# Expert blocks of 128 rows in place of 256 in a decoder layer with a routed feed-forward

**Profiler page.** One profiled execution on the slowest core, in us unless ns is written; L12 is line 12 of the kernel. 1 busy time (PEld: TensorE's weight loads), 2 busy tenths in 40 slices (PEclk: granted clock), 3 DMA queues, 4 the chain that ended last, 5 costly groups with the idle time before them and its releaser, 6 DMA issues. The chain is left out here.

```text
span 828.4 us, 20993 instructions
## 1 busy us (share of the span) xinstructions
PE 583.3 (70%) x7302; PEld 457.1 (55%) x7355; DVE 486.5 (59%) x1236; ACT 302.2 (36%) x595; POOL 364.9 (44%) x429
## 2 busy tenths in 40 slices
PE   2677679878878878888978985732029999999000
PEld 0445457656656656665666764522019999999000
DVE  5545587777777777787778779537002222222295
ACT  2050345344344344344435463311004444444033
POOL 6060341451451441441443334867723555455176
PEclk9996899989989989999999998575559999999555
DMA  3524652572562572463464206119924444443352
GB/s 120 98 92 105 148 150 71 114 166 72 98 167 71 98 167 78 91 168 98 78 159 119 36 26 151 45 36 201 119 64 135 134 146 134 145 136 105 109 151 63
DMA packets 133513, 92.43 MB, mean 112 GB/s; under 512 B 25688, under 2 KB 125016, under 8 KB 133432
## 3 DMA queue, kind: packets, MB, share of 16 engines
q1 hardware_dynamic: 128888, 81.90, 40.8%
q0 software_dynamic: 4544, 9.35, 4.0%
HBM read 52.23 MB, written 38.19 MB: 109 GB/s over the span
## 5 line engine op out<-in xcount | busy, mean ns | idle before, releaser
L698 ACT ACTIVATE probs<-bank 128x512 f32<-128x512 f32 (+1 forms) x256 | 150.8, 595 | 189.0 <-PE bank L580 186.8
L888 POOL TENSOR_SCALAR_AFFINE_SELECT probs<-probs 128x512 f32<-128x512 f32 x128 | 79.9, 636 | 137.3 <-ACT probs L698 137.0
L774 DVE TENSOR_REDUCE row_max_self<-bank 128x4 f32<-128x512 f32 x128 | 86.6, 687 | 76.6 <-PE bank L562 75.9
L1224 POOL DMA_INDIRECT result_dram<-result,where x78 | 74.7, 957 | 88.5 <-DVE result L1204 72.7
L1183 ACT ACTIVATE hidden<-bank,b_all 128x256 f32<-128x256 f32 x156 | 65.0, 471 | 77.2 <-PE bank L1145 76.5
L774 DVE TENSOR_REDUCE row_max_cross<-bank 128x4 f32<-128x480 f32 x128 | 80.7, 650 | 19.7 <-PE bank L562 18.3
L562 PE MATMUL bank<-k_pack_self,q_diag_self 96*128 96x128 bf16 x512 | 56.7, 240 | 29.6 <-DMA q_diag_self<-q_dram 25.0
L1155 PEld LDWEIGHTS bank<-w_all,hidden 128*128 128x128 f32 x624 | 75.6, 192 | 2.0
L1145 PE MATMUL bank<-x_t,w 128*128 128x256 f32 x312 | 75.9, 387 | 0.0
L1155 PE MATMUL bank<-w_all,hidden 128*128 x624 | 75.8, 275 | 0.0
L619 PE MATMUL bank<-probs,head_ones 128*32 128x128 f32 (+1 forms) x2048 | 71.4, 282 | 0.0
(11 more groups left out here) (254 smaller groups left out, 1015.0 us busy)
## 6 DMA issues: line engine op xcount, KB each, us to landing
w<-in_L_xattn_e_w SPq DMA_DIRECT2D x39, 256.0 KB, 2.6
k_pack_self<-k_dram SPq DMA_DIRECT2D x16, 384.0 KB, 4.8
q_diag_self<-q_dram SPq DMA_DIRECT2D x32, 192.0 KB, 5.5
q_diag_cross<-q_dram SPq DMA_DIRECT2D x32, 192.0 KB, 6.1
k_pack_cross<-k_dram SPq DMA_DIRECT2D x16, 360.0 KB, 5.2
x_rows<-rows_dram SPq DMA_DIRECT2D x39, 129.0 KB, 2.2
q_dram<-q_parts_self SPq DMA_DIRECT2D x16, 256.0 KB, 2.5
q_dram<-q_parts_cross SPq DMA_DIRECT2D x16, 256.0 KB, 2.5
```

The lines of the kernel that those rows point to most:

```text
L698: nc.scalar.activation(probs[0:keys, b % 2, 4 * u:4 * u + 4].rearrange("p h q -> p (h q)"), t_bank[u % 2][0:keys, :], ACT.Exp, scale=SCORE ...
L774: nc.vector.tensor_reduce(row_max[k_][:, b_, 4 * u:4 * u + 4], n_bank[u % 2][:, 0:4 * keys].rearrange("p (h k) -> p h k", h=4), AX.X, ALU. ...
L888: nc.gpsimd.affine_select(out=p, in_=p, compare_op=ALU.is_ge, fill=0.0, base=0, pattern=[[0, 4], [1, SQ]], channel_multiplier=-1).then_inc ...
L1224: nc.gpsimd.indirect_dma_start(result_dram, bass.IndirectOffsetOnAxis(ap=where[r][:, a:a + 1], axis=0), res[r][:, a, :], None).then_inc(pl ...
```

**Old kernel.**

| | before |
|---|---|
| time, median of 3 (range) | 829.89 us (827.18 to 833.94) |
| span of the profiled execution | 828.4 us |
| TensorE busy, of 640 to 760 us | 120 of 120 us, granted clock 1.00 |
| ScalarE busy, of 640 to 760 us | 53.4 us |
| VectorE busy, of 640 to 760 us | 30.6 us |
| GpSimd busy, of 640 to 760 us | 60.5 us |
| share of the 16 DMA engines, of 640 to 760 us | 0.43 to 0.48 in stretches of 20 us |
| blocks in the expert stage | 39 |

**Task.**

```python
def _moe(x, rw, rb, w1, b1, w2, b2):          # D=128, E=8, FF=512, K=2
    xf = x.reshape(T, D)
    topw, topi = jax.lax.top_k(softmax(xf @ rw + rb), K)
    topw = softmax(topw)
    combine = zeros((T, E)).at[arange(T)[:, None], topi].add(topw)
    h = gelu(einsum('td,edf->etf', xf, w1) + b1[:, None, :])
    eo = einsum('etf,efd->etd', h, w2) + b2[:, None, :]
    return einsum('etd,te->td', eo, combine)
x = layernorm(x + self_attention(x)); x = layernorm(x + cross_attention(x, encoder))
x = layernorm(x + _moe(x))
```

**Change tried.** BLK goes from 256 to 128. What follows from it in lines that the diff doesn't show: BLOCKS = 2·4096/BLK + 7 goes from 39 to 71; SPARE stays 7 and PADS stays 15, but each pad is 128 rows; every block loads 128 rows (one column of tiles, NT2 = 1) and the whole w1; the up matmuls and Gelus work on 128 columns, the down product has 4 matmuls in place of 8, one transpose in place of two, and one scatter in place of two. The loop over blocks runs 16 times in place of 8, four blocks a turn. The diff makes the table's count of blocks of one expert (before, 16 thresholds of 256) follow with 32 thresholds of 128.

```diff
-BLK = 256
+BLK = 128
+STEPS = TOK // BLK
...
-    jt = sb("r_jt", [1, 16]); nb3 = sb("r_nb3", [1, E_, 16]); nb = sb("r_nb", [1, E_])
+    jt = sb("r_jt", [1, STEPS]); nb3 = sb("r_nb3", [1, E_, STEPS]); nb = sb("r_nb", [1, E_])
...
-            nc.gpsimd.iota(jt[:], [[BLK, 16]], base=0, channel_multiplier=0, allow_small_or_imprecise_dtypes=True).then_inc(consts, 1)
+            nc.gpsimd.iota(jt[:], [[BLK, STEPS]], base=0, channel_multiplier=0, allow_small_or_imprecise_dtypes=True).then_inc(consts, 1)
...
-            link(v.tensor_tensor(nb3[:], count.unsqueeze(2).to_broadcast([1, E_, 16]), jt[:].unsqueeze(1).to_broadcast([1, E_, 16]), ALU.is_gt))
+            link(v.tensor_tensor(nb3[:], count.unsqueeze(2).to_broadcast([1, E_, STEPS]), jt[:].unsqueeze(1).to_broadcast([1, E_, STEPS]), ALU.is_gt))
```

**Outcome.** Change in run time: +6.7%.

| | before | after |
|---|---|---|
| time, median (range, runs) | 828.53 us (822.62 to 833.94, 4) | 884.58 us (878.14 to 888.07, 4) |
| ratio to before, 95% interval | 1 | 1.0675 (1.0605 to 1.0744) |
| span of the profiled execution | 828.4 us | 882.8 us |
| blocks, mean distance of two row loads | 39, 3.74 us | 71, 2.88 us |

The kernel got 56 us slower. The loss is in the expert stage: 39 x 3.74 = 146 us of blocks have become 71 x 2.88 = 204 us. The distances are means over the steady part of the stage, from the starts of SyncE's row issues. The median before is 828.53 us and not 829.89, since a fourth run stands behind it.

What follows compares the result with a forecast made beforehand. The prediction took SyncE's fixed work per block, in place of TensorE, to bound the expert stage: 829.9 + 17 (SyncE) + 4 (waits) - 2 (pipeline fill and drain), about 849 us; it forecast 848 us, range 830 to 868.

Steps and rivals of the forecast that it cites:

- the step that was right: Expert stage: SyncE's two table reads and two DMA issues per block hide under 3.73 us, not under 1.87; TensorE stops bounding.
- SyncE's term of the sum: Expert stage: SyncE needs 2.29 us a block, so 71 blocks take 162.6 us, 17 us over the 145.5 before.
- the other side: SyncE's register work is much shorter in the warm loop than in the first blocks; TensorE stays the bound, about 817 us.
- waits stacked on SyncE's chain: Expert stage: waits on top of SyncE's own work for each block add perhaps 4 us in all.
- a loop over w1: w1's issue waits for the up product two blocks earlier: a block every 1.9 us, or 2.2 if landings take 3.2.
- Traffic: Expert stage: w1 is not smaller, so DMA traffic per us rises by about two fifths, which could slow w1's landing.
- TensorE's gain: Expert stage: a half-block needs about 1.87 us, 71 take 132 to 134; about 12 us gained if TensorE stayed the bound.
- The scatter's ring of four buffers: Expert stage, result scatters: the ring is about as tight as the w1 loop; no size of its own given.

**Why the prediction missed the size.**

**The main cause, and the step that was right.** The prediction said that TensorE would stop being the bound, because SyncE's work for a block (two table reads and two DMA issues) costs the same whatever the block's size, and hides under a block of 3.73 us but not under half of one. That is what happened: SyncE's work, and a loop of waits that hangs on it, set the pace. Blocks of 128 rows took 2.88 us each, 71 of them 204 us in place of 39 at 3.74 us, 146 us, and the kernel went from 828.5 to 884.6 us. Adding one table read to SyncE's work cost 18.8 us, and taking one away gave 19.5 us. With the rows issued ahead of the w1, one read less and four row buffers together, the time fell to 844.8 us, 40 of the 56 us. The direction was right, but 884.6 us lies outside the range of 830 to 868, and the rise was three times what was forecast.

**The step that failed: SyncE's term of the sum, 2.29 us a block and 17 us in all.** It was read from the first two blocks, which run as straight code. In the loop over blocks SyncE needs 1.86 to 1.89 us, in place of about 1.70, from a w1 issue to the next row issue, and 2.44 where the program loop over four blocks jumps back to its start, which makes 2.55 us a block: 71 x 2.55 - 145.5 is 36 us, not 17. The prediction named the other side, that SyncE's work would be shorter in the loop than in the first blocks; the sign was the other way.

**The second term that failed: waits stacked on SyncE's chain, perhaps 4 us in all,** a figure without a row. They came to (2.88 - 2.55) x 71 = 23 us. The prediction saw a loop over w1 (issue, landing in 2.6 us, up product) and feared a slower landing. The loop that closed is another: w1's wait for the up product two blocks earlier stands in SyncE's queue ahead of the next block's rows; these need SyncE's reads (1.9 to 2.4 us), land about 2 us later, and their transpose stands on TensorE ahead of the up product for which the w1 of two blocks on waits. One pass over two blocks is 5.5 to 6.0 us. Each leg is shorter than a block was before; two in-order queues and the two buffers of w1 join them. That a read of 0.55 us, added or taken away, moved a block by about half of itself (0.25 and 0.27 us) fits a loop over two blocks, but doesn't prove it: with the read added, SyncE's own work alone comes to 3.05 of 3.13 us. What shows the loop is the order: with the rows issued ahead of the w1, and nothing else changed, the kernel took 869.4 us, 15 less, and SyncE's waits for up products were gone. In the steady part that took a block from 2.88 to 2.72 us, 11 us in all. The rest of the 23 us came back as waits of the row issue for VectorE.

**Traffic.** The prediction feared two fifths more of it per us. With 513 KB for a block of 256 rows and 384 KB for one of 128 (rows, w1 and result) that needs a block about every 2.0 us; by the prediction's own 2.29 it is about a fifth. The trace has 139 GB/s before and 136 after, since the blocks came slower than forecast, and with only a quarter of each w1 loaded the share of the DMA engines fell from 0.48 to 0.24 and the time stayed (886.4 us). The w1 reload isn't the cause.

**TensorE's gain, 12 us had it stayed the bound.** It wasn't there to be had: a block of 128 rows without waits took 2.03 us, not 1.87, so 71 make 144 us against 145.5. The up product took 0.93 us to the next start and the down product 0.99, where half of the old distances is 0.87 and 0.90. The old up product used each loaded weight for 256 columns, the new one for 128. That can't be all of it: the down product used each loaded weight for 128 columns in both kernels and lost as much. The reason wasn't measured.

**The scatter's ring of four buffers, called about as tight as the w1 loop.** It doesn't set the pace of the changed kernel: in 160 us of its trace TensorE never waited for VectorE, and with four row buffers, so that rows no longer waited for the row numbers of two blocks ago, the time was 883.8 us, no change. It is the next limit by the trace. In the kernel of 844.8 us VectorE waited 56.2 us in 140 for scatters of four blocks ago, and addition, scatter, landing, copy of row numbers and next addition but one closed a loop of 4.84 us over two blocks, 2.42 us a block in place of 2.03. No kernel without that loop was run, so the last 16 us are argued and not shown.

**Two pages beside the trace.** The rows' landing went only from 2.2 to 1.9 us when their bytes were halved. The Trainium skill, "DMA: Bandwidth & Descriptors", section on the anatomy of one DMA, says of the GpSimd path that about 2 us of a transfer are fixed, mostly the confirmation that the last byte has landed. These loads were issued by SyncE; the trace is like the rule in that most of the 1.9 us doesn't go with the bytes, and it can't show what the time is spent on. The Trainium skill, "Perfetto Trace Analysis", in the summary of the profiler's windows, says that a sequencer's time in a semaphore wait lies outside what is reported. The trace agrees: a w1 issue that came 1.06 us behind the row issue, in place of 0.52, has a row of 0.33 us like the others. SyncE's table reads are no waits, and they stand in no busy row of this trace either, so its 2.55 us a block had to be read from the distances between its issues.

**What to carry to other kernels.**

Before making blocks smaller, write down what each block costs whatever its size, above all on the engine that issues the DMAs, and read it from the distance between issues inside the loop, not from the first blocks; if it is over the new block's matmul time, that engine sets the pace. Then follow every wait in an in-order queue to what stands behind it: a wait for one buffer also delays the next load, and two such queues can close a loop that more buffers for the delayed load don't open. Put the load that is needed first, and whose wait is over first, ahead in the queue. Behind the limit that is taken away stands the next: here 2.88 us a block, then 2.55, then 2.42, before TensorE's 2.03 is reached.

**What the runs showed of the hardware.**

- One table read on SyncE (an int32 from SBUF into a register, with its bounds) took 0.55 to 0.56 us in straight code, from the shortest distances between a w1 issue and the next row issue with one, two and three reads (1.11, 1.67, 2.22 us). Inside the loop taking one away gave 0.54 to 0.74 us, and adding one cost 0.33 to 0.55. A direct DMA issue took 0.33 us.
- The turn of SyncE's loop over four blocks cost about 0.55 us beyond a plain block with two reads (2.44 against 1.87 us), and about 0.35 with three (2.77 against 2.42).
- A GpSimd indirect scatter held its queue 0.96 us and landed 2.5 us (2.8 with blocks every 2.4 us) after its issue; it started about 0.9 us after the addition that released it had ended (addition 708.02 to 708.31, scatter 709.20).
